# Two similarity layers on eight cores: squares by whole tiles on ScalarE, and raw rows as three bf16 parts for part of the blocks

## The chip, the cores and the metric

One Trainium2 chip, eight cores. Each core computes one of eight slabs of channels and none talks to another. The metric is the device time of the slowest core in microseconds. A core has TensorE (PE: matmuls, and PEld for its weight loads), VectorE (DVE), ScalarE (ACT), GpSimd (POOL) and SyncE (SP), which here issues all the DMAs. Each engine works through its own instruction list in order, and the engines meet through semaphores.

## What is computed

```python
def conv(x):                              # x: [2, 256, 256, 384], float32
    s = box_sum(x, 2, 5)                  # 5 wide along the second axis
    num = box_sum(s * s, 3, 20)           # 20 wide along the channels
    d = box_sum(box_sum(x * x, 2, 5), 3, 20)
    return nan_to_num(num / (d * norm))
def gn(v):                                # 32 groups of 12 channels
    return (v - mean) / sqrt(var + 1e-5)  # over both axes and the group's channels
x = x + conv(gn(x))
x = x + conv(gn(x))
```

## The kernel before

A core holds 132 channels of one image of 256 x 256. The partition is the position along the axis of the 5-wide window (two halves of 128), and 16 image rows make a tile of 32 segments (16 rows by 2 halves), each of 132 channels, 528 bytes in a row. A visit is one tile, and a block is a quarter of it: 4 rows, 8 segments. A layer is 16 visits, 64 blocks, and `q` counts blocks through both layers (0 to 63, 64 to 127). Eight tile slots stay in SBUF. Layer 0 visits the tiles backwards and layer 1 forwards, so that the tiles last visited need no reload.

The kernel opens with all 16 tiles read once and measured by DVE (`bn_stats`), then the group means go to all partitions (`mean_row`). Then each block goes through this:

- POOL `centre(q)` (L287): `centred` = tile minus `mean_row`. ACT `squares(q)` (L354): `square` = `centred` squared, in two halves.
- PE `squares_summed(q)` (L515, into `t_ps`): 8 fp32 matmuls with `square` as weights and the window matrix `band_w` moving, 130 columns each. The trace records each fp32 matmul as two.
- ACT `take_t` (L364): `top` = scaled `t_ps` rounded to bf16. DVE `cut_mid` (L733): `mid` = scaled `t_ps` minus `top`, fp32. POOL `cut_low` (L306): `low` = `mid` minus the top half of each of its words, bf16. The top 16 bits of an fp32 word, read in place, are a bf16 number, so `top`, the top halves of `mid`, and `low` are three bf16 parts that add up to the fp32 value.
- PE `den_summed(q)` (L559, into `den_ps`): 24 bf16 matmuls, 3 parts by 8 pixel groups, with the channel window `band_b` moving (120 columns in layer 0, 108 in layer 1).
- PE `rows_summed(q)` (L539, into `s_ps`): 8 fp32 matmuls with the raw tile rows as weights and `band_w` moving, 130 columns. ACT `take_s` (L372): `sT` = scaled and shifted `s_ps`, squared. PE `num_summed(q)` (L576, into `num_ps`): 8 fp32 matmuls.
- ACT `logs` (L413) and `powers` (L419) make a first guess of 1/den in `shared`, DVE refines it in `approach` (L689) and `refine` (L698), and `weigh` (L711) multiplies by `num_ps`. In layer 0 DVE also adds the terms of two edge channels: `whole_den` (L718) ahead of `logs`, `whole_num` (L723) ahead of `weigh`. POOL `add_ratio(q)` (L298) adds the result onto the tile. In layer 0 DVE also measures the finished tiles for layer 1 (L613).

The order on each engine is written out in its loop over `q`, and nothing overtakes:

```python
pool:   cut_low(q + 1); centre(q + 3); add_ratio(q)
act:    take_t(q + 1); logs(q); powers(q); squares(q + 2); take_s(q + 1)
pe:     squares_summed(q + 1); den_summed(q); rows_summed(q + 1); num_summed(q)
vector: whole_den(q); cut_mid(q + 1); measure; approach(q); refine(q); whole_num(q); weigh(q); measure
```

`den_summed(q)` waits for `low_cut` of block q and for `refined` of q-1. `num_summed(q)` waits for `weighed` of q-1, `squares_summed(q + 1)` for `mid_cut` of q, and `add_ratio(q)` for `weighed` of q.

## Time and profile before

| what | value |
|---|---|
| median of 3 runs | 999.91 us (999.81 to 1000.7) |
| the profiled execution's own time | 998.74 us |
| its span, slowest core (core 4) | 996.9 us; the others 995.4 to 996.6 |
| busy: PE, POOL, DVE, ACT | 87%, 80%, 78%, 71% of the span |
| start until the first block's sums | about 119 us, bound by loading |
| layer 0, layer 1 | about 119 to 555 us, 570 to 994 us |

The span runs from the first to the last instruction of the slowest core. The shares are averages over the opening, the two layers and the gap between them, so they say little about which engine sets the pace inside a layer. The order of the instructions in time does.

### The profile page before, as it was taken

The numbers are of one execution on the slowest core, as the hardware profiler recorded it, in microseconds if no ns is written. First come the engines' busy times: TensorE is split into PE (matmuls) and PEld (weight loads), VectorE is DVE, ScalarE is ACT, GpSimd is POOL, SyncE is SP. The second block draws the span as 40 slices with busy tenths as digits, with TensorE's granted clock in tenths as the row PEclk, the third lists the DMA queues.
The fourth block names the chain that finished last, engine by engine and source line by source line (L and its number), as shares of the span: only waits on it lengthen the run. The fifth ranks groups of instructions, "written<-read, shape, count | busy, mean of one in ns | idle before, by whom it ended". The sixth has DMA issues, their size and how long they took to land.

```text
span 996.9 us, 22512 instructions; the slowest of 8 cores (995.4 to 996.9 us)
## 1 busy us (share of the span) xinstructions
PE 870.1 (87%) x9266; PEld 855.2 (86%) x9266; DVE 781.2 (78%) x1083; ACT 704.9 (71%) x1177; POOL 799.3 (80%) x394
## 2 busy tenths in 40 slices
PE   0000499999999999999999899999999999999997
PEld 0000289999999999999999599999999999999997
DVE  4889768999999999999999867666667666676666
ACT  0000188888888888888887288888888888888885
POOL 0000179999999999999998499999999999999996
PEclk9999999999999999999999999999999999999999
DMA  9999302444444442000000004444434442211114
GB/s 290 344 338 338 107 2 88 145 144 146 153 149 164 162 164 88 2 2 2 2 2 2 1 2 176 173 176 151 162 144 179 156 173 88 88 70 70 71 66 164
DMA packets 9462, 123.27 MB, mean 124 GB/s; under 512 B 1168, under 2 KB 1424, under 8 KB 2192
## 3 DMA queue, kind: packets, MB, share of 16 engines
q1 hardware_dynamic: 9360, 121.82, 34.3%
q8 instruction: 74, 1.21, 0.5%
q14 instruction: 28, 0.23, 0.1%
HBM read 69.92 MB, written 51.90 MB: 122 GB/s over the span
## 4 chain that ended last, share of the span: by engine, by line
PE 79%; DVE 9%; DMA 8%; SPq 2%; ACT 1%; issue 1%; another core or an unknown queue 0%; POOL 0%; POOLq 0%; ACTq 0%; DVEq 0%
PE s_ps L539 21%; PE t_ps L515 21%; PE num_ps L576 21%; PE den_ps L559 14%; DMA tile<-x_dram 5%; DMA band_c<-bands_c_dram 4%; DVE stats L613 2%; DVE den_ps L689 1%; DVE shared L698 1%; DVE shared L711 1%; DVE mid L733 1%; PE t_ps L469 1%; PE num_ps L462 1%; SPq L241 1%; SPq L239 1%
## 5 line engine op out<-in xcount | busy, mean ns | idle before, releaser
L287 POOL TENSOR_TENSOR centred<-tile,mean_row 128x1024 f32<-128x1024 f32 (+3 forms) x130 | 294.6, 2268 | 125.1 <-DVE mean_row L649 125.1
L298 POOL TENSOR_TENSOR tile<-tile,shared 128x960 f32<-128x960 f32 (+1 forms) x129 | 272.1, 2110 | 32.5 <-DVE shared L711 32.5
L306 POOL TENSOR_TENSOR low<-mid 128x1024 bf16<-128x1024 f32 (+3 forms) x131 | 242.7, 1854 | 37.2 <-DVE mid L733 37.1
L539 PE MATMUL s_ps<-band_w,tile 128*128 128x130 f32 (+1 forms) x2048 | 256.1, 278 | 0.0
L515 PE MATMUL t_ps<-band_w,square 128*128 128x130 f32 (+1 forms) x2048 | 250.8, 275 | 1.6 <-DVE mid L733 1.6
L576 PE MATMUL num_ps<-band_c,sT 128*128 128x120 f32 (+1 forms) x2048 | 249.5, 275 | 0.0
L364 ACT ACTIVATE top<-t_ps,rvar_col 128x512 bf16<-128x512 f32 (+1 forms) x256 | 175.6, 687 | 96.3 <-PE t_ps L515 78.5
L576 PEld LDWEIGHTS num_ps<-band_c,sT 128*128 128x128 f32 (+1 forms) x2048 | 240.1, 193 | 0.1
L515 PEld LDWEIGHTS t_ps<-band_w,square 128*128 128x128 f32 (+1 forms) x2048 | 237.6, 187 | 2.7 <-DVE mid L733 1.8
L539 PEld LDWEIGHTS s_ps<-band_w,tile 128*128 128x128 f32 (+1 forms) x2048 | 237.2, 187 | 0.0
L733 DVE SCALAR_TENSOR_TENSOR mid<-t_ps,rvar_col,top 128x1024 f32<-128x1024 f32 (+3 forms) x131 | 164.7, 1258 | 92.5 <-ACT top L364 90.6
L613 DVE BATCH_NORM_STATS2 stats<-tile 128x6 f32<-128x384 f32 (+3 forms) x357 | 166.7, 522 | 24.6 <-DMA tile<-x_dram 24.6
L689 DVE SCALAR_TENSOR_TENSOR den_ps<-den_ps,shared 128x960 f32<-128x960 f32 (+1 forms) x129 | 143.1, 1109 | 52.6 <-ACT shared L419 51.3
L413 ACT ACTIVATE shared<-den_ps 128x480 f32<-128x480 f32 (+1 forms) x254 | 131.6, 549 | 56.4 <-DVE den_ps L718 56.4
L559 PE MATMUL den_ps<-band_b,top 128*128 128x120 bf16 (+1 forms) x1024 | 161.9, 214 | 3.5 <-DVE shared L698 2.9
L559 PE MATMUL den_ps<-band_b,low 128*128 128x120 bf16 (+1 forms) x1024 | 161.9, 214 | 0.0
L559 PE MATMUL den_ps<-band_b,mid 128*128 128x120 bf16 (+1 forms) x1024 | 161.7, 214 | 0.0
L372 ACT ACTIVATE sT<-s_ps,less_col,rstd_col 128x1024 f32<-128x1024 f32 (+1 forms) x128 | 153.4, 1199 | 0.4 <-PE s_ps L539 0.4
L711 DVE SCALAR_TENSOR_TENSOR shared<-num_ps,shared 128x960 f32<-128x960 f32 (+1 forms) x129 | 141.8, 1100 | 9.5 <-DVE num_ps L723 0.8
L698 DVE SCALAR_TENSOR_TENSOR shared<-den_ps,shared 128x960 f32<-128x960 f32 (+1 forms) x129 | 141.8, 1100 | 4.3
L354 ACT ACTIVATE square<-centred 128x512 f32<-128x512 f32 (+1 forms) x256 | 143.1, 610 | 2.2 <-POOL centred L287 2.2
L419 ACT ACTIVATE shared<-shared 128x480 f32<-128x480 f32 (+1 forms) x254 | 133.6, 580 | 0.0
(59 smaller groups left out, 393.0 us busy)
## 6 DMA issues: line engine op xcount, KB each, us to landing
tile<-x_dram SPq DMA_DIRECT2D x23, 2112.0 KB, 29.4
out_dram<-tile SPq DMA_DIRECT2D x15, 2112.0 KB, 7.1
first_layer_out<-tile SPq DMA_DIRECT2D x8, 2112.0 KB, 15.5
tile<-first_layer_out SPq DMA_DIRECT2D x8, 2112.0 KB, 9.7
tile<-x_dram SPq DMA_DIRECT2D x2, 1056.0 KB, 44.9
out_dram<-tile SPq DMA_DIRECT2D x3, 528.0 KB, 3.2
out_dram<-tile SPq DMA_DIRECT2D x2, 264.0 KB, 2.1
band_w<-bands_w_dram SPq DMA_DIRECT2D x1, 512.0 KB, 43.8
```

Source lines behind the costliest of these rows:

```text
L287: nc.gpsimd.tensor_tensor(centred[q % 2][:, segs, 0:n], rows[:, segs, 0:n], mean_row[:, 0:n].unsqueeze(1).to_broadcast([P, count, n]), ALU ...
L298: nc.gpsimd.tensor_tensor(rows[:, segs, 0:n], rows[:, segs, 0:n], ratio[:, segs, :], ALU.subtract).then_inc(rows_out, 1)
L306: nc.gpsimd.tensor_tensor(low[q % 2][0:n, bank], mid[q % 2][0:n, bank], top_half(mid[q % 2][0:n, :])[:, bank], ALU.subtract).then_inc(low_ ...
L364: nc.scalar.activation(top[q % 2][0:n, bank], t_ps[0:n, bank], ACT.Copy, scale=rvar_col[0:n, :]).then_inc(t_taken, 1)
L372: nc.scalar.activation(sT[q % 2][0:n, :], s_ps[0:n, :], ACT.Square, bias=less_col[0:n, :], scale=rstd_col[0:n, :]).then_inc(s_taken, 1)
L515: last = nc.tensor.matmul(t_ps[0:n, into:into + WN], square[q % 2][:, (2 * b + r) * HALVES + j, 0:n], band_w[:, 1, j, at:at + WN], start=( ...
L539: last = nc.tensor.matmul(s_ps[0:n, into:into + WN], rows[:, (2 * b + r) * HALVES + j, 0:n], band_w[:, 0, j, at:at + WN], start=(r == 0 an ...
L559: last = nc.tensor.matmul(den_ps[:, b * BANK + s * m:b * BANK + (s + 1) * m], part, band_b[0:n, at:at + m], start=(s == 0 and i == 0), sto ...
L576: last = nc.tensor.matmul(num_ps[:, b * BANK + s * m:b * BANK + (s + 1) * m], sT[q % 2][0:n, pixels], band_c[0:n, at:at + m], start=(s == ...
L613: last = nc.vector.bn_stats(stats[:, k, column * 6:(column + 1) * 6], tile[:, :, CG * k:CG * (k + 1)])
L689: nc.vector.scalar_tensor_tensor(sums, sums, TINY, guess, ALU.add, ALU.mult).then_inc(near_done, 1)
L733: nc.vector.scalar_tensor_tensor(mid[q % 2][0:n, bank], t_ps[0:n, bank], rvar_col[0:n, :], top[q % 2][0:n, bank], ALU.mult, ALU.subtract). ...
```

## The change

- SBUF: 7 tile slots in place of 8, so one tile more is stored and loaded between the layers. `centred` is gone. `square` holds a whole tile in each of its two buffers, and `rows_mid` and `rows_low` are new.
- `centre` and `squares` stay for the first two visits of each layer alone, both written into `square`. For the other 14 visits ACT makes the squares straight from the tile (`tile_squares`): one instruction for a channel group of 12 over all 32 segments, with the group's mean as bias. That is 11 a visit in layer 0 and 10 in layer 1, spread as 2 or 3 to a block over the four blocks that end two ahead of the visit.
- For the blocks that `in_thirds` names, `rows_summed` takes three bf16 parts of the raw rows: 24 bf16 matmuls in place of 8 fp32 ones. The first part is the top halves of the tile's words, and the others are the top halves of `rows_mid` and `rows_low`. In layer 0 these are the odd blocks from 11 on (27 of them), and in layer 1 all but each fourth from 75 on (40).
- `rows_mid` and `rows_low` of such a block are made by POOL. In layer 1 the `rows_mid` of each block with q % 4 == 0 is made by DVE instead (13 of them).
- DVE makes `band_wb`, a bf16 copy of the window matrix, once.

```diff
-SLOTS = 8
+SLOTS = 7
+CENTRED_VISITS = 2
...
+def top_half_rows(rows):
+
+    return rows.bitcast(BF16).rearrange("p s (c two) -> p s c two", two=2)[:, :, :, 1]
...
-        centred = [sb(f"centred{i}", [P, BSEG, P]) for i in range(2)]
-        square = [sb(f"square{i}", [P, BSEG, P]) for i in range(2)]
+        square = [sb(f"square{i}", [P, SEGS, P]) for i in range(2)]
+        rows_mid = [sb(f"rows_mid{i}", [P, BSEG, P]) for i in range(2)]
+        rows_low = [sb(f"rows_low{i}", [P, BSEG, P], BF16) for i in range(2)]
...
+        def square_groups(layer):
+
+            return -(-IN[layer] // CG)
...
+        def squares_of(q, layer):
+
+            visit, e = divmod(q + 2, BLOCKS)
+            target = visit + 1
+            if target // TILES != layer or target % TILES < CENTRED_VISITS:
+                return target, range(0)
+            n = square_groups(layer)
+            return target, range(n * e // BLOCKS, n * (e + 1) // BLOCKS)
+
+        def in_thirds(q):
+
+            if q < NBLOCK:
+                return q % 2 == 1 and q >= CENTRED_VISITS * BLOCKS + 2
+            return q % 4 != 2 and q >= NBLOCK + CENTRED_VISITS * BLOCKS + 2
+
+        def mid_on_vector(q):
+            return in_thirds(q) and q >= NBLOCK and q % 4 == 0
+
+        def vector_mids_until(q):
+            return sum(mid_on_vector(p) for p in range(q + 1))
+
+        def thirds_until(q):
+            return sum(in_thirds(p) for p in range(q + 1))
+
+        split_blocks = [q for q in range(LAYERS * NBLOCK) if in_thirds(q)]
...
+                    if layer == 1:
+                        pool.wait_ge(t_summed, 2 * NBLOCK)
                     n = IN[layer]
                     for part in pieces(q, FIRST):
                         segs = slice(part.start * PSEG, part.stop * PSEG)
                         count = segs.stop - segs.start
-                        nc.gpsimd.tensor_tensor(centred[q % 2][:, segs, 0:n], rows[:, segs, 0:n],
+                        into = square[visit % 2][:, e * BSEG + segs.start:e * BSEG + segs.stop, 0:n]
+                        nc.gpsimd.tensor_tensor(into, rows[:, segs, 0:n],
                                                 mean_row[:, 0:n].unsqueeze(1).to_broadcast([P, count, n]),
                                                 ALU.subtract).then_inc(rows_centred, 1)
...
+                def cut_rows_mid(q):
+                    visit, e = divmod(q, BLOCKS)
+                    k = thirds_until(q) - 1
+                    n = IN[q // NBLOCK]
+                    rows = place(q)[1][:, :, 0:n]
+                    if visit % TILES >= SLOTS:
+                        pool.wait_ge(*fetched(visit))
+                    if k >= 2:
+                        pool.wait_ge(s_summed, split_blocks[k - 2] + 1)
+                    nc.gpsimd.tensor_tensor(rows_mid[k % 2][:, :, 0:n], rows, top_half_rows(rows), ALU.subtract
+                                            ).then_inc(rows_mid_cut, 1)
+
+                def cut_rows_low(q):
+                    k = thirds_until(q) - 1
+                    if mid_on_vector(q):
+                        pool.wait_ge(rows_mid_cut_by_vector, vector_mids_until(q))
+                    else:
+                        pool.wait_ge(rows_mid_cut, k + 1 - vector_mids_until(q))
+                    n = IN[q // NBLOCK]
+                    mid_rows = rows_mid[k % 2][:, :, 0:n]
+                    nc.gpsimd.tensor_tensor(rows_low[k % 2][:, :, 0:n], mid_rows, top_half_rows(mid_rows), ALU.subtract
+                                            ).then_inc(rows_low_cut, 1)
...
-                        if q + 3 < end:
+                        if q + 3 < start + CENTRED_VISITS * BLOCKS:
                             centre(q + 3)
+                        if q + 2 < end and in_thirds(q + 2):
+                            cut_rows_low(q + 2)
                         add_ratio(q)
+                        if q + 3 < end and in_thirds(q + 3) and not mid_on_vector(q + 3):
+                            cut_rows_mid(q + 3)
...
+                def tile_squares(q):
+                    layer = q // NBLOCK
+                    visit, groups = squares_of(q, layer)
+                    if len(groups):
+                        if visit % TILES >= SLOTS:
+                            act.wait_ge(*fetched(visit))
+                        act.wait_ge(t_summed, 2 * BLOCKS * (visit - 1))
+                        rows = tiles[tile_of(visit) % SLOTS]
+                        for k in groups:
+                            c = slice(CG * k, min(CG * (k + 1), IN[layer]))
+                            nc.scalar.activation(square[visit % 2][:, :, c], rows[:, :, c], ACT.Square, scale=-1.0,
+                                                 bias=mean_row[:, CG * k:CG * k + 1]).then_inc(tile_squared, 1)
...
+                        tile_squares(q)
...
+                    if in_thirds(q):
+                        pe.wait_ge(constants_set, 2)
+                        pe.wait_ge(rows_low_cut, thirds_until(q))
                     if q >= 1:
                         pe.wait_ge(s_taken, q)
                     for b in range(2):
@@ -536,10 +647,19 @@
                             for j in range(HALVES):
                                 at = HALF_COL[j]
                                 into = b * BANK + r * W + at
-                                last = nc.tensor.matmul(s_ps[0:n, into:into + WN],
-                                                        rows[:, (2 * b + r) * HALVES + j, 0:n],
-                                                        band_w[:, 0, j, at:at + WN], start=(r == 0 and j == 0),
-                                                        stop=(r == 1 and j == HALVES - 1), skip_group_check=True)
+                                seg = (2 * b + r) * HALVES + j
+                                if in_thirds(q):
+                                    k, band = (thirds_until(q) - 1) % 2, band_wb[:, j, at:at + WN]
+                                    parts = (top_half_rows(rows[:, :, 0:P])[:, seg],
+                                             top_half_rows(rows_mid[k][:])[:, seg], rows_low[k][:, seg, :])
+                                else:
+                                    parts, band = (rows[:, seg, 0:n],), band_w[:, 0, j, at:at + WN]
+                                height = P if in_thirds(q) else n
+                                for i, part in enumerate(parts):
+                                    last = nc.tensor.matmul(s_ps[0:height, into:into + WN], part, band,
+                                                            start=(r == 0 and j == 0 and i == 0),
+                                                            stop=(r == 1 and j == HALVES - 1 and i == len(parts) - 1),
+                                                            skip_group_check=True)
...
+                def cut_rows_mid(q):
+                    visit, e = divmod(q, BLOCKS)
+                    k = thirds_until(q) - 1
+                    rows = place(q)[1][:, :, 0:IN[1]]
+                    if visit % TILES >= SLOTS:
+                        dve.wait_ge(*fetched(visit))
+                    if k >= 2:
+                        dve.wait_ge(s_summed, split_blocks[k - 2] + 1)
+                    nc.vector.tensor_tensor(rows_mid[k % 2][:, :, 0:IN[1]], rows, top_half_rows(rows), ALU.subtract
+                                            ).then_inc(rows_mid_cut_by_vector, 1)
...
+                        nc.vector.tensor_copy(band_wb[:], band_w[:, 0, :, :]).then_inc(constants_set, 1)
...
+                        if q + 3 < end and mid_on_vector(q + 3):
+                            cut_rows_mid(q + 3)
```

GpSimd in the middle of layer 0, before. The list is a block's three instructions, over and over: `low` of block q+1, `centred` of q+3, and the addition onto the tile for q.

```order
L306 TENSOR_TENSOR low0<-mid0 128x1024
L287 TENSOR_TENSOR centred0<-tile2,mean_row 128x1024
L298 TENSOR_TENSOR tile3<-tile3,shared 128x8x120
L306 TENSOR_TENSOR low1<-mid1 128x1024
L287 TENSOR_TENSOR centred1<-tile2,mean_row 128x1024
```

GpSimd in the middle of layer 0, after:

```order
L379 TENSOR_TENSOR rows_low0<-rows_mid0 128x1024
L389 TENSOR_TENSOR tile4<-tile4,shared 128x8x120
L397 TENSOR_TENSOR low1<-mid1 128x1024
L389 TENSOR_TENSOR tile4<-tile4,shared 128x8x120
L368 TENSOR_TENSOR rows_mid1<-tile3 128x1024
L397 TENSOR_TENSOR low0<-mid0 128x1024
L379 TENSOR_TENSOR rows_low1<-rows_mid1 128x1024
```

In place of one `centred` a block there is now one `rows_low` and one `rows_mid` in two blocks. `rows_low` stands between `low` and the addition of an odd block. `rows_mid` stands between the addition of an even block and the next `low`, where nothing stood before.

GpSimd in layer 1, after, four blocks from a q with q % 4 == 0 on, and the first two instructions of the next:

```order
L397 TENSOR_TENSOR low1<-mid1 120x1024
L389 TENSOR_TENSOR tile2<-tile2,shared 128x8x108
L368 TENSOR_TENSOR rows_mid0<-tile2 128x8x120
L397 TENSOR_TENSOR low0<-mid0 120x1024
L379 TENSOR_TENSOR rows_low0<-rows_mid0 128x8x120
L389 TENSOR_TENSOR tile2<-tile2,shared 128x8x108
L397 TENSOR_TENSOR low1<-mid1 120x1024
L379 TENSOR_TENSOR rows_low1<-rows_mid1 128x8x120
L389 TENSOR_TENSOR tile2<-tile2,shared 128x8x108
L368 TENSOR_TENSOR rows_mid0<-tile3 128x8x120
L397 TENSOR_TENSOR low0<-mid0 120x1024
L379 TENSOR_TENSOR rows_low0<-rows_mid0 128x8x120
```

Before, these were 12 instructions for four blocks, three kinds of 4. Now they are 13: 4 `low`, 4 additions, 3 `rows_low` and 2 `rows_mid`.

VectorE in layer 1, before, one block and the first instruction of the next:

```order
L733 SCALAR_TENSOR_TENSOR mid0<-t_ps,rvar_col,top0 120x1024
L689 SCALAR_TENSOR_TENSOR den_ps<-den_ps,shared 128x2x432
L698 SCALAR_TENSOR_TENSOR shared<-den_ps,shared 128x864
L711 SCALAR_TENSOR_TENSOR shared<-num_ps,shared 128x864
L733 SCALAR_TENSOR_TENSOR mid1<-t_ps,rvar_col,top1 120x1024
```

and after, in a block with q % 4 == 1:

```order
L853 SCALAR_TENSOR_TENSOR mid0<-t_ps,rvar_col,top0 120x1024
L809 SCALAR_TENSOR_TENSOR den_ps<-den_ps,shared 128x2x432
L818 SCALAR_TENSOR_TENSOR shared<-den_ps,shared 128x864
L831 SCALAR_TENSOR_TENSOR shared<-num_ps,shared 128x864
L865 TENSOR_TENSOR rows_mid0<-tile2 128x8x120
L853 SCALAR_TENSOR_TENSOR mid1<-t_ps,rvar_col,top1 120x1024
```

One instruction came in between `weigh` (L711, now L831) and the next `mid`. It is the only one of the four kinds here whose two tensors both lie in SBUF: `t_ps`, `den_ps` and `num_ps` are PSUM.

## Rows read from the trace of the kernel before

**Rows 1.** Busy time by window, inside layer 0 and inside layer 1.

```profile
core 4: us, PE busy (x) PEld busy (x) DVE busy (x) ACT busy (x) POOL busy (x), PEclk, DMA share, GB/s
200.00:440.00 240.00, 240.00 (x2590) 239.54 (x2590) 218.39 (x307) 198.34 (x324) 230.26 (x109) 1.00 0.36 121
600.00:900.00 300.00, 300.00 (x3312) 299.36 (x3311) 205.08 (x185) 245.38 (x415) 278.50 (x139) 1.00 0.39 146
```

**Rows 2.** Timeline in layer 0: start, duration, instruction, [idle before <- releaser].

```profile
304.70 0.10 PEld L559 LDWEIGHTS den_ps<-band_b,top 128*128 128x128 bf16 x1
...
306.02 1.86 PEld L539 LDWEIGHTS s_ps<-band_w,tile 128*128 128x128 f32 x16
...
306.27 0.18 DVE L718 TENSOR_TENSOR den_ps<-den_ps,extra_addden 128x16 f32<-128x16 f32 x1 [0.31 <-PE den_ps L559]
...
306.49 1.03 ACT L413 ACTIVATE shared<-den_ps 128x480 f32<-128x480 f32 x2 [0.79 <-DVE den_ps L718]
...
307.81 1.86 PEld L576 LDWEIGHTS num_ps<-band_c,sT 128*128 128x128 f32 x16
...
311.02 1.16 DVE L711 SCALAR_TENSOR_TENSOR shared<-num_ps,shared 128x960 f32<-128x960 f32 x1
```

**Rows 3.** Timeline of POOL in layer 0.

```profile
305.57 2.23 POOL L298 TENSOR_TENSOR tile<-tile,shared 128x960 f32<-128x960 f32 x1 [0.28 <-DVE shared L711]
...
312.26 2.23 POOL L298 TENSOR_TENSOR tile<-tile,shared 128x960 f32<-128x960 f32 x1 [0.27 <-DVE shared L711]
314.44 1.89 POOL L306 TENSOR_TENSOR low<-mid 128x1024 bf16<-128x1024 f32 x1
316.29 2.38 POOL L287 TENSOR_TENSOR centred<-tile,mean_row 128x1024 f32<-128x1024 f32 x1
318.93 2.22 POOL L298 TENSOR_TENSOR tile<-tile,shared 128x960 f32<-128x960 f32 x1 [0.25 <-DVE shared L711]
```

**Rows 4.** Timeline in layer 1, one block.

```profile
701.14 0.10 PEld L559 LDWEIGHTS den_ps<-band_b,top 120*128 120x128 bf16 x1
...
702.34 1.84 PEld L539 LDWEIGHTS s_ps<-band_w,tile 128*120 128x120 f32 x16
...
703.61 1.89 POOL L306 TENSOR_TENSOR low<-mid 120x1024 bf16<-120x1024 f32 x1 [0.47 <-DVE mid L733]
...
704.11 1.86 PEld L576 LDWEIGHTS num_ps<-band_c,sT 120*128 120x128 f32 x16
...
706.32 1.06 DVE L711 SCALAR_TENSOR_TENSOR shared<-num_ps,shared 128x864 f32<-128x864 f32 x1
707.15 1.51 ACT L364 ACTIVATE top<-t_ps,rvar_col 120x512 bf16<-120x512 f32 x2 [1.05 <-PE t_ps L515]
707.66 2.02 POOL L298 TENSOR_TENSOR tile<-tile,shared 128x864 f32<-128x864 f32 x1
707.67 0.10 PEld L559 LDWEIGHTS den_ps<-band_b,top 120*128 120x128 bf16 x1
```

**Rows 5.** Groups by form: out<-in, count | busy us, mean ns | idle before.

```profile
L287 POOL TENSOR_TENSOR centred<-tile,mean_row 128x1024 f32<-128x1024 f32 x63 | 149.4, 2371 | 0.0
...
L287 POOL TENSOR_TENSOR centred<-tile,mean_row 128x960 f32<-128x960 f32 x63 | 140.5, 2230 | 0.0
...
L306 POOL TENSOR_TENSOR low<-mid 128x1024 bf16<-128x1024 f32 x63 | 119.2, 1892 | 4.7 <-DVE mid L733 4.7
...
L354 ACT ACTIVATE square<-centred 128x512 f32<-128x512 f32 x128 | 73.5, 628 | 1.2 <-POOL centred L287 1.2
...
L306 POOL TENSOR_TENSOR low<-mid 120x512 bf16<-120x512 f32 x4 | 4.1, 1039 | 0.4 <-DVE mid L733 0.4
```

**Rows 6.** Timeline at the start of layer 0: VectorE beside GpSimd.

```profile
119.06 4.82 POOL L287 TENSOR_TENSOR centred<-tile,mean_row 128x512 f32<-128x512 f32 x3 [118.62 <-DVE mean_row L649]
...
120.48 0.30 DVE L657 COPY rstd_row<-den_ps 128x132 f32<-128x132 f32 x1
...
120.81 0.78 DVE L634 TENSOR_SCALAR extra_scale<-share_col,rstd_row 128x2 f32<-128x2 f32 x1
...
121.51 2.40 DVE L635 TENSOR_SCALAR extra_scale<-share_col,mean_row,rstd_row 128x3 f32<-128x3 f32 x1
...
124.14 0.27 DVE L777 CAST band_b<-band_c 128x228 bf16<-128x228 f32 x1
```

More of the change, by code:

```diff
@@ L187, in counted, with centred_half @@
             return q + 1 + sum(p <= q for p in halved)
+        def centred_half(q, b):
+            layer = q // NBLOCK
+            before = layer * (CENTRED_VISITS * BLOCKS + 1)
+            return before + q - layer * NBLOCK + 2 - (1 - b if q in FIRST else 0)
         def counted_half(q, halved, b):
@@ L195, in pieces, with arrived, fetched, wait_squared @@
             return [slice(0, 1), slice(1, 2)] if q in halved else [slice(0, 2)]
-        def landed(tile, n):
-            return tile_landed[tile % SLOTS], 16 * (n - (tile % SLOTS >= SLOTS - HALVED and n > 1))
+        arrivals = [t % SLOTS for t in range(WHOLE)] + [
+            tile_of(layer * TILES + v) % SLOTS for layer in range(LAYERS) for v in range(SLOTS, TILES)]
+        def arrived(i):
+            return tile_landed[arrivals[i]], 16 * arrivals[:i + 1].count(arrivals[i])
+        def fetched(visit):
+            layer, v = divmod(visit, TILES)
+            return arrived(WHOLE + layer * (TILES - SLOTS) + v - SLOTS)
+        def square_groups(layer):
+            return -(-IN[layer] // CG)
+        def wait_squared(engine, q, b):
+            visit, e = divmod(q, BLOCKS)
+            layer, v = divmod(visit, TILES)
+            if v < CENTRED_VISITS:
+                engine.wait_ge(rows_squared, 2 * (layer * CENTRED_VISITS * BLOCKS + v * BLOCKS + e) + b + 1)
+            else:
+                engine.wait_ge(tile_squared, sum(square_groups(u // TILES) for u in range(visit + 1)
+                                                 if u % TILES >= CENTRED_VISITS))
+        def squares_of(q, layer):
[16 more added lines that the diff above has]
+        split_blocks = [q for q in range(LAYERS * NBLOCK) if in_thirds(q)]
         def both_banks(ps, layer):
@@ L242, in _ @@
                 sp.dma_start(band_c[:], bands_c).then_inc(consts_landed, 16)
+                stored = [0] * SLOTS
                 for layer in range(LAYERS):
                     source = (x, kept)[layer]
+                    again = TILES - SLOTS
                     for v in range(layer * TILES, (layer + 1) * TILES):
                         s = tile_of(v) % SLOTS
-                        first_half = v % TILES < SLOTS
-                        if layer == 0 and not first_half:
+                        replaced = v % TILES < again
+                        if layer == 0 and not replaced:
                             break
@@ L257, in _ @@
                                                  ).then_inc(tile_stored[s], 16)
+                                    stored[s] += 1
                             continue
@@ L261, in _ @@
                         sp.dma_start(rows_of(target, tile_of(v)), tiles[s][:]).then_inc(tile_stored[s], 16)
-                        if first_half:
-                            sp.wait_ge(tile_stored[s], 16 * (layer + 1))
+                        stored[s] += 1
+                        if replaced:
+                            sp.wait_ge(tile_stored[s], 16 * stored[s])
                             if layer == 0:
@@ L268, in _ @@
                 for s in range(SLOTS):
[L269 to L270 removed]
+                    sp.wait_ge(tile_stored[s], 16 * stored[s])
             @block.gpsimd
@@ L278, in centre @@
                         pool.wait_ge(mean_ready, layer + 1)
-                    if e == 0 and visit % TILES >= SLOTS:
-                        pool.wait_ge(*landed(tile_of(visit), 3 + layer))
-                    if q >= 2:
-                        pool.wait_ge(rows_squared, 2 * (q - 1))
+                    if layer == 1:
+                        pool.wait_ge(t_summed, 2 * NBLOCK)
                     n = IN[layer]
@@ L348, in squares @@
                     n = IN[q // NBLOCK]
[L349 to L350 removed]
+                    visit, e = divmod(q, BLOCKS)
                     for b in range(2):
[L352 to L355 removed]
+                        act.wait_ge(rows_centred, centred_half(q, b))
+                        part = square[visit % 2][:, e * BSEG + b * PSEG:e * BSEG + (b + 1) * PSEG, 0:n]
+                        nc.scalar.activation(part, part, ACT.Square).then_inc(rows_squared, 1)
+                def tile_squares(q):
+                    layer = q // NBLOCK
+                    visit, groups = squares_of(q, layer)
[8 more added lines that the diff above has]
+                                                 bias=mean_row[:, CG * k:CG * k + 1]).then_inc(tile_squared, 1)
                 def take_t(q):
@@ L446, in _ @@
                             powers(q)
-                        if q + 2 < end:
+                        if q + 2 < start + CENTRED_VISITS * BLOCKS:
                             squares(q + 2)
+                        tile_squares(q)
                         if q + 1 < end:
@@ L506, in squares_summed @@
                     n = IN[q // NBLOCK]
+                    visit, e = divmod(q, BLOCKS)
                     if q >= 1:
```

27 lines of the change are left out of this document (13 added, 14 removed).

## The prediction

> **What bounds the kernel now.** I read the windows first, to see whether one engine is full inside a layer. PE is busy for the whole of both windows, POOL for 96% of the one in layer 0 and 93% of the one in layer 1, DVE for 91% and 68%, ACT for 83% and 82% [rows 1]. So PE sets the pace, and POOL stands close behind it. Then the timeline, for the pace itself. In layer 0 POOL's additions start at 305.57, 312.26 and 318.93, which is 6.68 us a block [rows 3]. In layer 1 `den_summed` starts at 701.14 and again at 707.67, 6.53 us a block [rows 4]. PE's weight loads split a block: the 24 bf16 matmuls of `den` take 306.02 - 304.70 = 1.32 us with 120 columns and 702.34 - 701.14 = 1.20 us with 108, and the 8 fp32 matmuls of `s_ps` take 1.79 and 1.77 us [rows 2, 4].
>
> An engine that is 93 to 96% busy and works in order can't be judged by its sum alone. So the last thing to read is the loop that runs through the other engines: from the start of `den` of a block over its guess, refinement and weighting to POOL's addition. In layer 0 that is from 304.70 to the end of L711 at 311.02 + 1.16 = 312.18, and POOL adds at 312.26: **7.56 us** [rows 2, 3]. Inside it one waits for the other: `whole_den` waited for PE and `logs` for `whole_den` [rows 2]. In layer 1 it is 706.32 + 1.06 - 701.14 = 6.24 us, and with the same 0.08 us to the addition **6.32 us** [rows 4].
>
> **PE gains.** A column costs (1.32 - 1.20) / (24 x 12) = 0.42 ns. So 24 bf16 matmuls of 130 columns take 1.32 + 24 x 10 x 0.42 ns = 1.42 us. That is 0.37 us less than 1.79 in layer 0 and 0.35 less than 1.77 in layer 1 [rows 2, 4]. For 27 and 40 blocks this is 10 + 14 = 24 us, if everything else keeps up.
>
> **POOL's new instructions.** `rows_low` has the operand kinds of `low` (fp32 and the top halves of words in, bf16 out). At 1024 elements it takes 1.89 us, and at 960 it takes 1.89 - 64 x (1892 - 1039)/512 ns = 1.78 [rows 5]. `rows_mid` stands between two rows: it has the inputs of `low` and the fp32 output of `centred`. So it is 1.89 to 2.37 us at 1024 and 1.78 to 2.23 at 960 [rows 5]. I take the row that shares both inputs, 1.89 and 1.78, and keep the other end for the range. Back to back, an instruction of POOL starts about 0.04 us before the one ahead has ended (314.44 + 1.89 against 316.29) [rows 3].
>
> The Trainium skill (GPSIMD Engine Reference, 3.1 Elementwise) puts the cost of a two-input `tensor_tensor` on the one read port that its inputs share. That speaks for the same end: the inputs count and the output doesn't.
>
> **Layer 0: in order on POOL.** After the addition of an even block b, POOL now makes `rows_mid(b + 3)`, and only then `low(b + 2)`, for which PE waits ahead of `den(b + 2)`. The loop from `den(b)` to `den(b + 2)` is 7.56 to the addition, 2.18 for it (312.26 to 314.44), 1.85 for `rows_mid`, 1.89 for `low`, and about 0.1 to PE, the kind of gap seen from DVE to POOL (0.08): **13.58 us for two blocks**. Before, two blocks took 13.36 [rows 3]. Without the `rows_mid` in it this loop was 11.7 and slack. PE alone would need 13.36 - 0.37 = 12.99. So layer 0 gets slower by 0.22 us for each of 27 pairs, **+6 us**, and the gain of PE turns into its waits. With `rows_mid` at the upper end it is +0.70 a pair, +19 us. A second, smaller wait lies in the same pair: `rows_low(b + 1)` comes right behind `low(b)`, 1.85 us, while PE wants it after 1.32, but PE has time for that within the loop's length.
>
> **Layer 1: in order on POOL, and beside VectorE.** In four blocks POOL has 4 `low`, 3 `rows_low`, 4 additions and 2 `rows_mid`. From `den` of the first block (q % 4 == 0) the loop is 6.32 to its addition, then without a gap three additions of 1.99, `low` twice at 1.85 and once 1.89 to its end, two `rows_mid` and two `rows_low` of 1.75 each, and 0.1 to PE: 24.98 us. PE needs 4 x 6.53 - 3 x 0.35 = 25.07. Before, it was 26.12. So POOL and PE end level, and by this layer 1 would gain 1.05 us for each of 13.5 fours, 14 us.
>
> But there is DVE's `rows_mid`, and its price depends on what the two engines do to each other. All DVE's instructions beside POOL in [rows 2, 4] have a tensor operand in PSUM, and this one has none there. The start of layer 0 shows such a case. L634 and L635 work on two and three columns, with all operands in SBUF, and take 0.78 and 2.40 us. They end at 121.59 and 123.91. POOL's three `centred` run without a gap from 119.06 to 123.88, and the third, 1024 elements at 2.37 us [rows 5], began near 121.51. L657 with a PSUM source ran beside them in 0.30 us, and L777, all in SBUF, took 0.27 us for 228 columns once POOL had ended [rows 6]. So the two DVE instructions with only SBUF operands ended just as an instruction of POOL did. I take it that `rows_mid` on DVE does so too, and that POOL's next waits for it in turn. It comes up 6.24 us after `den` of its block, in the middle of POOL's `rows_low`, waits for its end, and then runs its 960 elements in about the 1.16 us that L711 takes for 960 [rows 2]. POOL's addition starts that much later. The price is bounded by 0 (side by side) and, should DVE lose its turn to the addition as well, by 2 us more. I take **1.15 us per four**: 24.98 + 1.15 = 26.13 against 26.12, and layer 1 gains **0**.
>
> The Trainium skill (SBUF — State Buffer, Who interferes with whom) states that a DVE instruction with two SBUF inputs contends with a GpSimd instruction that reads SBUF. By that rule the 14 us are gone, and without it they stand. The trace agrees so far as [rows 6] go.
>
> **ScalarE.** `squares` was two instructions of 512 elements a block at 0.63 us, eight a visit. Now there are 11 or 10 of 384 elements with runs of 12. Even at the full 0.63 us each they cost 11 x 0.63 - 8 x 0.52 = 2.8 us a visit more (0.52 being half the step from one pair to the next instruction, an estimate from the pair's overlap). ACT waits 0.79 us ahead of `logs` in a block of layer 0 and 1.05 ahead of `take_t` in layer 1 [rows 2, 4], 3.2 and 4.2 a visit. So it costs nothing. If they took 0.9 us, the cover would be gone and a visit would lose about 1 us, 28 in all.
>
> **No cost at all:** POOL's `centre` goes away only where its time is filled again. The bf16 copy of `band_w` comes behind L777, about 0.5 us, ahead of a `mid` that waits longer than that for ACT. The ninth tile stored and reloaded moves through DMA engines that are 36 to 39% busy [rows 1], more than a visit ahead of its use. The seventh slot less in the opening still leaves several loads queued. In the first two visits of a layer nothing changes.
>
> **The sum.** +6 in layer 0, 0 in layer 1, on the profiled execution's own 998.7 us: 1004.7. The median of the runs is 1.2 above that execution, so 1006 us.
>
> **The rivals.**
> 1. *Side by side*: DVE's `rows_mid` doesn't disturb POOL. Then layer 1 keeps its 14 us: 1006 - 14 = **992**, faster. For it: no subtraction of two SBUF tensors stands beside POOL in the rows, so only L634 and L635 speak against it, and they differ in kind (one tensor and scalars, all in SBUF). It decides at 0.6 us of disturbance per four.
> 2. *Dear `rows_mid`*: POOL takes 2.37 and 2.23 us. Layer 0 loses 19. Layer 1's loop grows by 0.9 to 27.0 with the disturbance, +12, giving 999.9 + 31 = **1030**. Without the disturbance it is 25.9, -3, giving **1015**.
> 3. *PE's gain comes through*: POOL's new instructions are so short (`rows_mid` at 1.3 us) that no loop binds: 999.9 - 24 = **976**. The 2-input rows of POOL, none under 1.66 ns an element, speak against it.
> 4. *Slow strided squares*, or the 24 matmuls no cheaper than 8 fp32 ones: the first +28 or more, **1034**. The second leaves layer 0 at its loop and gives the forecast's 1006 again.
>
> **Chances.** Forecast 0.40, side by side 0.20, dear `rows_mid` with disturbance 0.17 and without 0.10, PE's gain 0.08, slow squares 0.05. The range 988 to 1030 holds the forecast, side by side, dear `rows_mid` without disturbance and half of that with it: 0.79. A measurement of this kernel can tell some 0.2% from no change, 2 us. Faster by more than that: side by side, PE's gain and an edge of the forecast, 0.29. Within it: 0.08. Slower: 0.63.
>
> **What would show it.** In layer 0, additions of POOL 13.6 us apart by twos, PE waiting for `low` ahead of the `den` of even blocks from 12 on, some 0.1 to 0.5 us, and shortly for `rows_low`. `s_ps` of a split block in 1.42 us. `rows_mid` on POOL near 1.89 us. In layer 1, DVE's `rows_mid` recorded at 2 us or more (wait and work), with POOL's next addition moved behind it, and PE at 26.1 us per four. The forecast is wrong if `rows_mid` lies far from 1.89, if DVE's takes 1.1 us beside a POOL that runs on, or if the chain from `den` to the addition gets shorter than 7.56 us once PE waits.

## The result and the profile after

| | before | after |
|---|---|---|
| median of 11 runs each | 1000.05 us | 1002.61 us |
| ratio, 95% interval | | 1.0025 [1.0016, 1.0035] |
| profiled execution's own time, span | 998.74, 996.9 us | 1003.91, 1002.1 us |

The change makes the kernel 0.25% slower. The forecast was slower too, but by 0.6%, 6 us where 2.6 came. In the two profiled executions, by the median of the eight cores, the first addition of POOL comes 2.0 us later than before, blocks 8 to 60 take 3.9 us more, blocks 60 to 64 (the change of layers) the same, blocks 64 to 124 take 3.4 us less, and what follows 0.3 more.

The page of the changed kernel, the chain that ended last, by engine and by line:

```profile
PE 51%; POOL 30%; DMA 9%; DVE 4%; issue 3%; ACT 1%; SPq 1%; POOLq 0%; DVEq 0%; ACTq 0%
PE num_ps L696 14%; PE t_ps L623 13%; PE s_ps L659 13%; POOL tile L389 11%; PE den_ps L679 9%; POOL low L397 9%; POOL rows_low L379 6%; DMA tile<-x_dram 6%; POOL rows_mid L368 5%; DMA band_c<-bands_c_dram 4%; DVE stats L733 1%; PE t_ps L576 1%; DVE shared L831 1%; PE num_ps L569 1%; SPq L307 1%
```

POOL's addition, `low`, `rows_low` and `rows_mid` now hold 30% of it. On the page of the kernel before, POOL held 0% and PE 79%. The busy time in the windows of [rows 1] shows the same:

```profile
core 5: us, PE busy (x) PEld busy (x) DVE busy (x) ACT busy (x) POOL busy (x), PEclk, DMA share, GB/s
200.00:440.00 240.00, 233.04 (x2708) 229.60 (x2708) 215.54 (x303) 203.92 (x346) 209.61 (x107) 1.00 0.41 142
600.00:900.00 300.00, 293.05 (x3571) 289.56 (x3571) 224.17 (x196) 264.34 (x451) 280.69 (x147) 1.00 0.38 146
```

PE was busy for all 240 us of the first and is now for 233. And yet POOL has become less busy there, 210 us against 230. An engine can bind the kernel without being full.

**Layer 0.** POOL's timeline over one pair of blocks, and PE's weight loads at both ends of the pair:

```profile
329.11 2.23 POOL L389 TENSOR_TENSOR tile<-tile,shared 128x960 f32<-128x960 f32 x1 [1.69 <-DVE shared L831]
331.29 1.90 POOL L368 TENSOR_TENSOR rows_mid<-tile 128x1024 f32<-128x1024 f32 x1
333.14 1.90 POOL L397 TENSOR_TENSOR low<-mid 128x1024 bf16<-128x1024 f32 x1
335.00 1.90 POOL L379 TENSOR_TENSOR rows_low<-rows_mid 128x1024 bf16<-128x1024 f32 x1
...
342.63 2.23 POOL L389 TENSOR_TENSOR tile<-tile,shared 128x960 f32<-128x960 f32 x1 [1.69 <-DVE shared L831]
```

```profile
321.64 0.10 PEld L679 LDWEIGHTS den_ps<-band_b,top 128*128 128x128 bf16 x1
...
323.44 0.10 PEld L659 LDWEIGHTS s_ps<-band_wb,tile 128*128 128x128 bf16 x1 [0.52 <-issue]
...
324.78 1.86 PEld L696 LDWEIGHTS num_ps<-band_c,sT 128*128 128x128 f32 x16
...
335.16 0.10 PEld L679 LDWEIGHTS den_ps<-band_b,top 128*128 128x128 bf16 x1
```

`den` of an even block starts at 321.64 and of the next even one at 335.16: 13.52 us a pair, against 13.36 before [rows 3]. The loop closes row by row: 7.47 us from `den` to the addition at 329.11, 2.18, 1.85 and 1.90 for the three instructions of POOL, and 0.12 to PE at 335.16. Meanwhile POOL stood idle for 1.69 us ahead of that same addition. The 24 bf16 matmuls of a split block take 324.78 - 323.44 = 1.34 us, and PE waits 0.52 us ahead of them. That row names no releaser, but POOL's `rows_low` for this block runs from 321.48 to 323.38, and PE starts at 323.44.

**Layer 1.** Four blocks take 25.82 us in most of the layer (26.12 before), and 25.98 in the first fours that have parts. POOL and DVE around DVE's `rows_mid`:

```profile
701.15 1.06 DVE L831 SCALAR_TENSOR_TENSOR shared<-num_ps,shared 128x864 f32<-128x864 f32 x1
701.20 1.79 POOL L379 TENSOR_TENSOR rows_low<-rows_mid 128x960 bf16<-128x960 f32 x1
702.12 1.88 DVE L865 TENSOR_TENSOR rows_mid<-tile 128x960 f32<-128x960 f32 x1
702.95 2.95 POOL L389 TENSOR_TENSOR tile<-tile,shared 128x864 f32<-128x864 f32 x1
703.93 1.27 DVE L853 SCALAR_TENSOR_TENSOR mid<-t_ps,rvar_col,top 120x1024 f32<-120x1024 f32 x1
...
705.86 1.89 POOL L397 TENSOR_TENSOR low<-mid 120x1024 bf16<-120x1024 f32 x1
```

DVE's record starts at 702.12 and lasts 1.88 us: a wait until POOL's `rows_low` ends at 702.99, and about 1.0 us of work. POOL's addition, 2.03 us elsewhere, lasts 2.95. So each shuts the other out, and the disturbance costs POOL 0.92 us. `mid` is ready at 705.20, and `low` starts at 705.86, only when the addition has ended. So it is POOL that holds this block up, and not DVE's own queue.

**The end of layer 0.** On this core, the slowest, the join of DVE's statistics for layer 1:

```profile
552.98 0.20 DVE L747 COPY stats<-lane_mv 128x11 f32<-128x11 f32 x1
553.00 0.07 DVE L746 MEMSET stats<- 128x11 f32 x1
553.09 2.27 DVE L748 TENSOR_SCALAR stats<-lane_mv 128x11 f32<-128x11 f32 x1
553.11 2.21 POOL L389 TENSOR_TENSOR tile<-tile,shared 128x960 f32<-128x960 f32 x1
```

A scaling of 11 columns takes 2.27 us because it fell together with POOL's addition and waited for its end. Blocks 60 to 64 take 46.25 us on this core against 42.99 on core 3. The instruction stands in the program twice, and its line on cores 1, 0 and 5 (shortest/median/longest in ns) reads:

```profile
L748 DVE TENSOR_SCALAR stats<-lane_mv x2: 162/164/167, 103.0 to 550.9; 128x11 f32<-128x11 f32 x2
...
L748 DVE TENSOR_SCALAR stats<-lane_mv x2: 168/1220/2271, 103.7 to 552.2; 128x11 f32<-128x11 f32 x2
...
L748 DVE TENSOR_SCALAR stats<-lane_mv x2: 168/1220/2272, 103.8 to 553.1; 128x11 f32<-128x11 f32 x2
```

Cores 0 and 5 are the two slowest of this execution, 1001.3 and 1002.1 us. On the other six it took 0.17 us, and they end at 998.0 to 1000.1.

The join isn't all that spreads the cores here. On core 4 the scaling took 0.16 us, and yet blocks 60 to 64 took 46.28 us. There it was TensorE's granted clock. The windows at the start of layer 1, on core 4 and then the middle one on core 3:

```profile
572.00:576.00 4.00, 3.42 (x15) 2.59 (x15) 1.21 (x7) 1.72 (x4) 4.00 (x3) 0.63 0.00 0
576.00:580.00 4.00, 2.44 (x12) 2.12 (x11) 1.50 (x2) 2.89 (x5) 2.21 (x3) 0.50 0.01 2
580.00:584.00 4.00, 4.00 (x34) 3.94 (x34) 0.03 (x1) 2.00 (x4) 2.56 (x2) 0.59 0.00 0
```

```profile
576.00:580.00 4.00, 2.37 (x19) 2.02 (x18) 1.41 (x2) 3.45 (x6) 3.33 (x3) 1.00 0.01 2
```

The third number from the end is the granted clock: 0.50, the lower of its two levels (1.2 and 2.4 GHz), against 1.00. PE had had only 15 matmuls in the 7 us before 572, on core 3 as few as 14. From the last addition of layer 0 to the first of layer 1 it is 22.7 us on all eight cores of the kernel before, with the clock at 1.00 in each window of 4 us. In the changed kernel it is 22.8 to 23.0 us on the three cores that kept the clock (0, 3 and 5), 23.8 to 24.2 on four whose clock fell in part of this stretch, and 26.1 on core 4. Why some cores lose it and others don't, no run here shows.

### The profile page after: what moved, and what is told of

The parts are those of the page before. It is cut to its first block, busy times and chain, and to the rows that moved or that the text cites. A ratio compares the mean times of both kernels' runs of the same rounds, so it can differ in the third digit from the quotient of the medians.

```text
span 1002.1 us, 23721 instructions; the slowest of 8 cores (998.0 to 1002.1 us)
## 1 busy us (share of the span) xinstructions
PE 852.4 (85%) x9802; PEld 829.5 (83%) x9802; DVE 805.7 (80%) x1097; ACT 733.4 (73%) x1247; POOL 773.2 (77%) x403
## 4 chain that ended last, share of the span: by engine, by line
PE 51%; POOL 30%; DMA 9%; DVE 4%; issue 3%; ACT 1%; SPq 1%; POOLq 0%; DVEq 0%; ACTq 0%
PE num_ps L696 14%; PE t_ps L623 13%; PE s_ps L659 13%; POOL tile L389 11%; PE den_ps L679 9%; POOL low L397 9%; POOL rows_low L379 6%; DMA tile<-x_dram 6%; POOL rows_mid L368 5%; DMA band_c<-bands_c_dram 4%; DVE stats L733 1%; PE t_ps L576 1%; DVE shared L831 1%; PE num_ps L569 1%; SPq L307 1%
## 5 line engine op out<-in xcount | busy, mean ns | idle before, releaser
L389 POOL TENSOR_TENSOR tile<-tile,shared 128x960 f32<-128x960 f32 (+1 forms) x129 | 284.4, 2205 | 84.7 <-DVE shared L831 84.7
L696 PE MATMUL num_ps<-band_c,sT 128*128 128x120 f32 (+1 forms) x2048 | 253.3, 277 | 0.0
L460 ACT ACTIVATE square<-tile,mean_row 128x384 f32<-128x384 f32 (+1 forms) x294 | 158.4, 602 | 0.0
L831 DVE SCALAR_TENSOR_TENSOR shared<-num_ps,shared 128x960 f32<-128x960 f32 (+1 forms) x129 | 141.8, 1100 | 9.6 <-PE num_ps L696 1.1
L355 POOL TENSOR_TENSOR square<-tile,mean_row 128x1024 f32<-128x1024 f32 (+3 forms) x18 | 37.0, 2063 | 127.2 <-DVE mean_row L769 127.2
L379 POOL TENSOR_TENSOR rows_low<-rows_mid 128x960 bf16<-128x960 f32 (+1 forms) x67 | 122.4, 1828 | 0.0
L659 PE MATMUL s_ps<-band_w,tile 128*128 128x130 f32 (+1 forms) x976 | 122.1, 277 | 0.0
```

Of the source, the lines that this page charges most:

```text
L379: nc.gpsimd.tensor_tensor(rows_low[k % 2][:, :, 0:n], mid_rows, top_half_rows(mid_rows), ALU.subtract).then_inc(rows_low_cut, 1)
L389: nc.gpsimd.tensor_tensor(rows[:, segs, 0:n], rows[:, segs, 0:n], ratio[:, segs, :], ALU.subtract).then_inc(rows_out, 1)
L460: nc.scalar.activation(square[visit % 2][:, :, c], rows[:, :, c], ACT.Square, scale=-1.0, bias=mean_row[:, CG * k:CG * k + 1]).then_inc(ti ...
L659: last = nc.tensor.matmul(s_ps[0:height, into:into + WN], part, band, start=(r == 0 and j == 0 and i == 0), stop=(r == 1 and j == HALVES - ...
L696: last = nc.tensor.matmul(num_ps[:, b * BANK + s * m:b * BANK + (s + 1) * m], sT[q % 2][0:n, pixels], band_c[0:n, at:at + m], start=(s == ...
```

## The experiments

A row of the table has the median and the ratio to the kernel before on the same chip. "Fours" are the steps between every fourth addition of POOL, as their median over the blocks that have parts. The rows come from three chips (e1 to e4, e5 to e8, e9 and e10), and the kernel before takes 997.4 to 1000.0 us on them. So rows are compared by their ratios.

| run | us | ratio, 95% interval | fours, layer 0 and 1 |
|---|---|---|---|
| e5 before again | 999.79 | 0.9997 [0.9987, 1.0007] | 26.71, 26.12 |
| e6 after again | 1002.16 | 1.0021 [1.0012, 1.0030] | 27.03, 25.82 |
| e1 no parts | 997.84 | 1.0004 [0.9995, 1.0013] | 26.71, 26.12 |
| e2 parts in layer 0 alone | 1002.49 | 1.0051 [1.0035, 1.0066] | 27.03, 26.12 |
| e3 `rows_mid` ahead of the addition | 978.25 | 0.9806 [0.9793, 0.9819] | 25.86, 25.09 |
| e4 statistics for DVE's `rows_mid` | 991.58 | 0.9942 [0.9924, 0.9960] | 27.03, 25.17 |
| e7 every `rows_mid` on POOL | 1011.22 | 1.0115 [1.0101, 1.0129] | 27.03, 26.65 |
| e8 e3 and e7 together | 988.42 | 0.9886 [0.9872, 0.9899] | 25.86, 25.83 |
| e9 join in block 62 | 999.21 | 1.0011 [1.0002, 1.0020] | 27.03, 25.82 |
| e10 e3, e9 and three split blocks more | 973.21 | 0.9750 [0.9736, 0.9763] | 25.86, 25.09 |

The theory is that of the forecast: `rows_mid` on POOL stands in a loop from `den` over the addition to the next `low`, and DVE's `rows_mid` shuts POOL out. The rivals were that the squares, the slot, or POOL's amount of work cost the time.

**e1, no parts.**

```diff
         def in_thirds(q):
-            if q < NBLOCK:
-                return q % 2 == 1 and q >= CENTRED_VISITS * BLOCKS + 2
-            return q % 4 != 2 and q >= NBLOCK + CENTRED_VISITS * BLOCKS + 2
+            return False
```

> The changed kernel with in_thirds false for every block: raw rows are summed in fp32 everywhere, no rows_mid and rows_low is made; the seven slots and the whole-tile squares stay. Theory (the rest of the change costs only in the opening and at the layer's end): additions 26.7 us apart by fours in layer 0 and 26.12 in layer 1, as before the change, first addition 1 to 3 us later than before, total 1001 to 1002 us. Rival (the whole-tile squares on ScalarE or the seventh slot slow the blocks): more than 26.75 or 26.15 by fours, total above 1003. Rival (the opening's delay is chance): total 1000.0.

Both layers went at the pace of before, and the total came within noise of it. So the whole-tile squares on ACT (607 ns for 384 elements) and the seventh slot cost nothing that can be measured, and the total shows nothing of the opening's delay that the theory had.

**e2, parts in layer 0 alone.** The last line of `in_thirds` returns False.

> The changed kernel with three bf16 parts in layer 0 alone, layer 1 all in fp32. Theory (loop through GpSimd in layer 0 costs 0.16 us a pair, layer 1 had gained 0.3 us a four): layer 0 stays at 27.03 us by fours, layer 1 goes back to 26.12; total 3 to 4 us above the changed kernel, 1006 us. Rival (the loss lies elsewhere, and layer 0 had gained): total below the changed kernel's 1002.6.

The layers went as expected. 1.0051 is 2.6 us above the changed kernel's 1.0025, a little under the 3 to 4 expected: layer 0 is where the parts lose, and layer 1 where they gain.

**e3, the order on POOL.**

```diff
-                        add_ratio(q)
                         if q + 3 < end and in_thirds(q + 3) and not mid_on_vector(q + 3):
                             cut_rows_mid(q + 3)
+                        add_ratio(q)
```

> The changed kernel with GpSimd's rows_mid(q + 3) put ahead of add_ratio(q) instead of behind it; nothing else. Theory (order on GpSimd: rows_mid stands in the loop from den over the addition to the next low): the loop of two blocks in layer 0 falls from 13.52 to 11.7 us and PE's own 12.99 binds, 26.0 us by fours (13.5 fours: -14 us); in layer 1 GpSimd's idle 0.9 us a four is filled and PE's 25.1 to 25.4 binds (-5 to -9 us); total 980 to 984 us. Rival (GpSimd's amount of work, or the waits of ScalarE and VectorE, bind and not its order): layer 0 stays above 26.7 by fours and the total within 3 us of 1002.6.

This decides it for the order. The same instructions in another order take 978.25 us. By the two ratios, 0.9806 against 1.0025, that is 22 us less than the changed kernel: 13.4 in blocks 8 to 60 and 8.8 in blocks 64 to 124. POOL's timeline in layer 0 of this kernel:

```profile
316.45 1.90 POOL L397 TENSOR_TENSOR low<-mid 128x1024 bf16<-128x1024 f32 x1
318.31 1.90 POOL L368 TENSOR_TENSOR rows_mid<-tile 128x1024 f32<-128x1024 f32 x1
320.92 2.24 POOL L389 TENSOR_TENSOR tile<-tile,shared 128x960 f32<-128x960 f32 x1 [0.72 <-DVE shared L831]
323.10 1.91 POOL L397 TENSOR_TENSOR low<-mid 128x1024 bf16<-128x1024 f32 x1
```

`rows_mid` now lies in the time in which POOL waited for DVE's weighting, and `low` follows the addition at once. The windows of this kernel:

```profile
core 6: us, PE busy (x) PEld busy (x) DVE busy (x) ACT busy (x) POOL busy (x), PEclk, DMA share, GB/s
200.00:440.00 240.00, 240.00 (x2816) 239.52 (x2815) 224.33 (x318) 211.66 (x363) 220.20 (x113) 1.00 0.42 138
600.00:900.00 300.00, 298.80 (x3698) 296.71 (x3697) 223.35 (x202) 268.46 (x456) 289.14 (x151) 1.00 0.39 148
```

PE is full again in layer 0, and does 2816 matmuls in the window against 2708 in the changed kernel. In layer 1 DVE's `rows_mid` still disturbs POOL, whose additions last 2205 ns there in the mean. It costs no time any more, as PE is busy for 298.80 of 300 us.

**e4, DVE's `rows_mid` replaced.** This kernel leaves the mid part of the 13 blocks unmade.

```diff
-                    nc.vector.tensor_tensor(rows_mid[k % 2][:, :, 0:IN[1]], rows, top_half_rows(rows), ALU.subtract
-                                            ).then_inc(rows_mid_cut_by_vector, 1)
+                    for part in range(2):
+                        last = nc.vector.bn_stats(stats[:, part, 0:6], rows[:, part * PSEG:(part + 1) * PSEG, :])
+                    last.then_inc(rows_mid_cut_by_vector, 1)
```

> The changed kernel with VectorE's rows_mid (13 in layer 1) replaced by two statistics instructions that read the same rows, about the same time on VectorE, one SBUF tensor in; the mid part of those blocks is left as it was, so the values are not right. Theory (a VectorE instruction with two SBUF tensors shuts GpSimd out while it runs): no GpSimd addition lasts 2.95 us any more, all near 2.03, the fours in layer 1 fall from 25.82 to 25.1 us (PE's own), total 8 to 9 us under the changed kernel. Rival (it is VectorE's time in its own queue that delays weighing): the fours stay at 25.8.

The group of POOL's additions in layer 1, in this kernel and then in the changed one:

```profile
L389 POOL TENSOR_TENSOR tile<-tile,shared 128x864 f32<-128x864 f32 x63 | 127.4, 2022 | 23.4 <-DVE shared L831 22.7
```

```profile
L389 POOL TENSOR_TENSOR tile<-tile,shared 128x864 f32<-128x864 f32 x63 | 139.5, 2215 | 20.3 <-DVE shared L831 20.3
...
L865 DVE TENSOR_TENSOR rows_mid<-tile 128x960 f32<-128x960 f32 x13 | 24.6, 1894 | 0.0
```

The additions lose 12.1 us of busy time in 63, 0.93 for each of DVE's 13 instructions, and the layer gains 0.65 us a four. So it is DVE's subtraction that shuts POOL out. DVE's queue is freer too (1.21 us for the two statistics instructions where the record of `rows_mid` has 1.89 with its wait), so the fours alone would not separate the two. The rows of the changed kernel do, as `mid` was ready before POOL took it up. That it is the subtraction's second SBUF operand, and not its kind, e4 alone doesn't show, since the statistics instruction is of another kind and writes little. The other rows speak for the operand. L831 reads one tensor in SBUF and writes 864 elements there, and it ran beside `rows_low` without lengthening it (1.06 and 1.79 us). No run has a subtraction of the same size with one operand in PSUM.

**e5 and e6, both kernels again, and e7 and e8, without DVE's help.** e5 and e6 are unchanged. In e7 `mid_on_vector` returns False, and e8 has that and the order of e3.

> The kernel before, unchanged, for its trace on this chip. Both theories: ratio 1.000; first addition of a core between 135 and 138 us, additions 26.71 and 26.12 us apart by fours.

> The changed kernel, unchanged, on this chip. Theory (what the change costs lies in its blocks: +3.9 us in layer 0, -3.2 in layer 1, under 1 elsewhere, and the opening that was 1 to 3 us later before was that chip's or that run's): total 1 to 2 us above the kernel before, the first addition within 0.5 us of the kernel before's on the median of the cores. Rival (the seventh slot makes the opening longer): total 2.5 us above or more, first addition 1 to 3 us later.

> The changed kernel with GpSimd making rows_mid of the blocks with q % 4 == 0 in layer 1 too, so that VectorE makes none. Theory (loop of a four through GpSimd, 24.9 us without VectorE's disturbance, plus one rows_mid of 1.75): 26.6 to 26.7 us by fours in layer 1, 13 x 0.8 = 11 us above the changed kernel. Rival (VectorE's disturbance costs as much as the instruction itself on GpSimd): fours stay at 25.8, same time as the changed kernel.

> rows_mid ahead of the addition, and all of them on GpSimd. Theory (with the order mended GpSimd's work binds in layer 1: 4 x 1.85 + 6 x 1.75 + 4 x 1.99 = 25.9 us): 25.9 by fours in layer 1 against 25.1 with VectorE's help, 10 us above the kernel with rows_mid ahead. Rival (PE's own 25.07 still binds, and VectorE's help is worth nothing): the same time as the kernel with rows_mid ahead.

In e5 the first additions came at 137.0 to 139.6 us where 135 to 138 stood. e6 minus e5, by the median of the eight cores: first addition +0.7 us, blocks 8 to 60 +3.9, 60 to 64 -0.5, 64 to 124 -3.4, the rest +0.6, in sum 1.3. But the total rose by 2.2, because it is that of the slowest core. In e6 that is core 7, with 46.25 us for blocks 60 to 64 and the long scaling again. The opening was 0.7 us later, inside its spread over the cores (2.6 us in e5), so the rival of a costly seventh slot isn't borne out. But it is more than the 0.5 that the theory allowed, and in the first pair of traces it was 2.0. Whether a part of it is real stays open.

In e7 a four takes 26.65 us, as expected for a loop that `rows_mid` joins. It is 9.4 us above the changed kernel, where 11 was expected. In e8 it takes 25.83, near the 25.9 of POOL's summed work, and the total is 8 us above e3, where 10 was expected. POOL is busy for 291 of the window's 300 us there, and PE for 293 (core 3). So that POOL's work is what binds is likely and not shown. DVE's help is worth 0.74 to 0.83 us a four, though it costs POOL 0.92.

**e9, the join moved.**

```diff
                         refine(q)
+                        if q == NBLOCK - 2:
+                            join_rest(1)
                         if layer == 0:
                             whole_num(q)
```

> The changed kernel with the three small instructions that join VectorE's first statistics (a memset, a copy, a scaling of 11 columns) moved from the end of block 61 into block 62, between refine and whole_num, where GpSimd stands idle before its addition. Theory (in block 61 the scaling starts within 10 ns of GpSimd's addition, and on the core where GpSimd is first VectorE waits 2.1 us for it; the slowest core of eight is often such a core): no scaling of 11 columns above 0.2 us in layer 1's join, blocks 60 to 64 take 43.0 to 44.5 us on every core, total 1 to 1.5 us below the changed kernel, ratio to the kernel before 1.0005 to 1.001. Rival (the spread of the slowest core comes from the opening): ratio stays at 1.002.

DVE's timeline on the slowest core of this kernel:

```profile
555.97 0.16 DVE L754 COPY stats<-lane_mv 128x11 f32<-128x11 f32 x1
555.99 0.07 DVE L753 MEMSET stats<- 128x11 f32 x1
556.03 0.17 DVE L755 TENSOR_SCALAR stats<-lane_mv 128x11 f32<-128x11 f32 x1
```

The scaling takes 0.17 us on all eight cores, and blocks 60 to 64 take 42.9 to 44.4 us. What spread is left is the clock: the four cores that took 43.9 us or more are those whose granted clock fell, to 0.57 to 0.60 in a window of 4 us. The ratio falls from 1.0021 and 1.0025 to 1.0011. The intervals overlap, so the size of this gain is less sure than its mechanism.

**e10, all together.** The edits of e3 and e9, and `CENTRED_VISITS * BLOCKS` in place of `CENTRED_VISITS * BLOCKS + 2` in `in_thirds`.

> rows_mid ahead of the addition, the join moved into block 62, and three blocks more in bf16 parts (9 in layer 0, 72 and 73 in layer 1). Theory (PE binds in both layers once the order is mended; a split block saves 0.35 to 0.42 us): 25.86 and 25.1 by fours, 1 us under the kernel with rows_mid ahead for the three blocks and up to 1 us for the join: ratio 0.978 to 0.980. Rival (GpSimd, still busy with centre in the first visits, delays the added blocks): ratio 0.981 or more.

973.21 us, ratio 0.9750: 2.5% faster than the kernel before, and the best of all. It came out better than expected. The three blocks gave 1.2 us, near the 1 expected. But in e3 blocks 60 to 64 had taken 44.8 to 46.8 us, 45.2 in the median, and here they take 42.7 to 42.9, so the change of layers gave 2.5 us in the median, and more on the slowest cores, where up to 1 was expected. In e3 the join's copy (L747) waits for POOL on all eight cores, 1.43 us each, and two cores lose the clock. In e10 the copy doesn't wait and no core loses the clock. The cores end within 2 us of each other (969.7 to 971.7).

## Why the forecast was right in its mechanism and wrong in its size

- **PE's gain**: the 24 matmuls of a split block take 1.34 us, not 1.42. The cost by the column (0.42 ns) from 108 and 120 columns gave too much. It didn't matter, as PE didn't bind.
- **`rows_mid` on POOL**: 1893 and 1782 ns, against 1894 for `low` with 1024 elements and 1783 for `rows_low` with 960. In these subtractions the inputs set the price and the output's type didn't. The Trainium skill (GPSIMD Engine Reference, 3.1 Elementwise) puts the cost of two inputs on the read port that they share, and the trace agrees.
- **Layer 0, +6 us forecast, +4 measured**: the loop was the right one, 13.52 us where 13.58 stood, and e3 shows it by taking `rows_mid` out of it. But what counts is its difference to 13.36: 0.16 instead of 0.22. The chain from `den` to the addition was 7.47 us once PE waited, not 7.56. An error of 0.06 us in a loop of 13.6 is over a quarter of this term.
- **Layer 1, 0 forecast, -3.4 us measured (blocks 64 to 124): this is the step that failed.** The loop without disturbance was right (25.82 - 0.92 = 24.90 where 24.98 stood, and e7 gives 26.65 - 1.75 = 24.90 too). The term that was mis-sized is the disturbance: 1.15 us stood, DVE's whole instruction. It costs POOL 0.92, as the two records overlap at both ends. By e4, which frees POOL of it, a four gains only 0.65, since then PE's own pace is next. A four took 25.82 us where 26.13 stood. That the forecast of 0 was the difference of two nearly equal terms, +1.15 and -1.14, made it fragile.
- **The direction was in part luck.** The two layers together cost 3.9 - 3.4 = 0.5 us, and the forecast had 6 for them, 5.5 too high. The measured +2.6 comes mostly from what the forecast put at nothing: the opening, the change of layers and the end, on the core that is slowest. These gave some 2 us of the error back.
- **Side by side, the rival** at 992 us, is what e4 tries out. By its ratio it stands at 994 us on the forecast's chip, 8 us under the changed kernel: a gain of layer 1 was there for a DVE instruction that doesn't shut POOL out. Layer 1 then keeps 11.5 us by the fours of e1 and e4 (blocks 64 to 124), not 14.
- **Costs set at nothing**: right for the squares, the slot, the stores and `band_wb` (e1). Missed was the change of layers. The join waited for POOL in the kernel before as well: its copy (L627) takes 1.43 us on all eight cores, in both traces. The change moves it to the start of POOL's addition, where it either gets ahead or waits for all of it. From the addition of block 61 to that of 63 it is 3.1 us longer on the cores that meet the wait, and the slowest core counts. Missed too was the granted clock at the start of layer 1, which in the first pair of traces fell on no core before and on five of eight after, for 1.0 to 3.3 us each.
- **What was not asked**: where POOL would stand idle. The loop's own numbers say that it waits ahead of the addition in every second block (1.69 us), right in front of the instruction that made `low` late. Changing the two places is worth 2.2%.

## What to carry to other kernels

Work that goes onto an engine with enough idle time can still cost: ask for each new instruction between which wait and which release it stands, and put it into the wait, not behind it. Here the same instructions gave 1.0025 in one order and 0.9806 in the other. And look at every VectorE instruction that runs beside GpSimd and has all its tensors in SBUF. A subtraction of two such tensors, a copy and a scaling waited for GpSimd here, the last two over 11 columns alone, and the subtraction made GpSimd wait in turn. `bn_stats` over the same rows didn't.

## What was not expected of the hardware

A VectorE scaling of 11 columns took 0.16 us on some cores and 2.27 us on others in one execution of one program, though on each it was recorded within 0.02 us of GpSimd's addition. Which of the two went first is told by who waited, not by the start times. All eight cores run the same program, and the time is that of the slowest. By the Trainium skill (SBUF — State Buffer, Who interferes with whom) the kinds `copy` and `tensor_scalar` can take the pair of ports that VectorE shares with GpSimd, when their operands allow it. The runs agree: with all operands in SBUF these were kinds that waited, and the statistics instruction with one SBUF operand in e4 didn't.
